# Layer-2 graph attention: steps of one key tile by 1024 queries in loops, against two key tiles by 512 queries written out

### What does this kernel compute?

```python
# second layer, h = relu(layernorm(x)), adj is 0/1, 4096 x 4096
q = einsum('nd,hdk->hnk', h, Wqs); k = einsum('nd,hdk->hnk', h, Wks); v = einsum('nd,hdk->hnk', h, Wvs)
scores = einsum('hqk,hmk->hqm', q, k) * kd ** (-0.5)
scores = scores + 0.01 * eye - 1e16 * (1.0 - maximum(adj, eye))
att = softmax(scores, axis=-1)
x = x + einsum('hqm,hmk,hko->qo', att, v, Wo)
```

### Which lines change?

An item is now one head and 512 queries: 64 items of 16 steps, and a step takes two key tiles (tile j of the first half of the keys and tile j of the second half) by 512 queries, so a step still has 1024 score columns. No engine loops over items: all 1024 steps are written out. TensorE's program goes in bursts of two steps: the quarter-array matmuls of both steps, the full score matmuls of both, and then the products with the values of the two steps that lie four steps back. The scores have three slots instead of two, the float16 parts six buffers instead of four, and the output accumulators two banks. The mask of a query block is held twice, so that one half can be loaded while the other is read, and keys are loaded as soon as an item is scored. Each item takes out its accumulators with two copies of 258 columns (before: three of up to 387).

```diff
-    NT, H, dh, N, VC, QB, QS = sh.NT, sh.H, sh.dh, sh.N, sh.VC, sh.QB, sh.QS
-    NI = sh.NB * H
-    OB = 3
-    NOB = -(-QS // OB)
-    HD = QS // 2
-    MC = 4
-    MT = NT // MC
-    LAG = 3
+    NT, H, dh, N, VC = sh.NT, sh.H, sh.dh, sh.N, sh.VC
+    QB = 512
+    QS = QB // P
+    NB = N // QB
+    NI = NB * H
+    NJ = NT // 2
+    S = NI * NJ
+    HC = N // 2
+    SLOTS = 3
+    BURST = 2
+    LAG = 4
     EB = 4
+    PB = 6
     CA = 640
-    MASK_INC = 64
+    OB = 2
+    NOB = QS // OB
+    MC = 2
+    MJ = NJ // MC
     ITEM_INC = 16 * 7
-    assert QB == 1024 and NT % EB == 0 and NI % 2 == 0
+    MASK_INC = 16 * 4
+    assert S % BURST == 0 and LAG % BURST == 0 and LAG < NJ
     with ExitStack() as ctx:
         s = Scope(nc, ctx, "at")
-        mask = s.sb("mask", [P, 2, HD, N], F16)
+        mask = s.sb("mask", [P, 2, 2, QS, HC], F16)
         ks = s.sb("ks", [P, 2, N], F16)
-        kd = s.sb("kd", [P, 2, N], F16)
+        kd = s.sb("kd", [P, 2, HC], F16)
         v = s.sb("v", [P, 2, NT * VC], F16)
         qa = s.sb("qa", [P, 2, QB], F16)
         qb = s.sb("qb", [P, 2, QB], F16)
-        e = s.sb("e", [P, EB, QB], F32)
-        phi = s.sb("phi", [P, EB, QB], F16)
-        plo = s.sb("plo", [P, EB, QB], F16)
+        e = s.sb("e", [P, EB, 2 * QB], F32)
+        phi = s.sb("phi", [P, PB, 2 * QB], F16)
+        plo = s.sb("plo", [P, PB, 2 * QB], F16)
         o = s.sb("o", [P, 2, QS, VC], F32)
         onum = s.sb("onum", [P, QS, dh], F32)
         oinv = s.sb("oinv", [P, NI, QS], F32)
         good = s.sb("good", [P, 2, NI * QS], F32)
         bad = s.sb("bad", [P, 3], F32)
         att = s.sb("att", [P, 2, QS, dh], F32)
-        psS = s.ps("psS", [P, 2, QB])
+        psS = s.ps("psS", [P, SLOTS, 2 * QB])
         psO = s.ps("psO", [P, NOB, 512])
 
-        mask_in = [s.sem(f"mask_in{m}") for m in range(MC)]
...
+            def load_keys(it):
+                k, b, h = it % 2, it // H, it % H
+                qcols, hrows = slice(b * QB, (b + 1) * QB), slice(h * dh, (h + 1) * dh)
+                parts = [(q[r:r + dh, k, :], of[hrows, qcols]) for q, of in ((qa, d.qhi), (qb, d.qlo)) for r in (0, dh)]
+                parts += [(ks[0:dh, k, :], d.khi[hrows, :]), (ks[dh:P, k, :], d.klo[hrows, :]), (kd[dh:P, k, :], d.khi[hrows, HC:N])]
                 for to, of in parts:
                     sp.dma_start(to, of).then_inc(item_in[k], 16)
+
+            def load_values(it):
+                sp.dma_start(v[:, it % 2, :], d.v[it % H]).then_inc(v_in[it % 2], 16)
+
+            for it in range(2):
+                load_keys(it)
+                load_values(it)
+            for it in range(NI):
+                k, b, h = it % 2, it // H, it % H
+                if it + 2 < NI:
+                    sp.wait_ge(scored, (it + 1) * NJ)
+                    load_keys(it + 2)
+                sp.wait_ge(att_ready, it + 1)
+                sp.dma_start(d.att[b * QB:(b + 1) * QB, h * dh:(h + 1) * dh].rearrange("(q p) d -> p q d", p=P), att[:, k]).then_inc(att_out[k], 16)
+                if it + 2 < NI:
+                    load_values(it + 2)
             for k in range(2):
+                sp.wait_ge(att_out[k], 16 * (NI // 2))
 
...
+            for b in range(NB):
+                if b > 1:
+                    pool.wait_ge(scored, (b - 1) * H * NJ)
+                for m in range(MC):
+                    cols = slice(m * MJ * P, (m + 1) * MJ * P)
+                    for r in range(2):
+                        for u in range(2):
+                            pool.dma_start(mask[r * dh:(r + 1) * dh, b % 2, u, :, cols],
+                                           maskD[b * QS:(b + 1) * QS, u * dh:(u + 1) * dh, r * HC + m * MJ * P:r * HC + (m + 1) * MJ * P]
+                                           .rearrange("q p n -> p q n")).then_inc(mask_in[b % 2][m], 16)
             spread_bad(nc, pool, bad, bad_ready, bad_spread)
+
+        def place(g):
+            it, j = g // NJ, g % NJ
+            return it, j, it % 2
 
...
+            def score_quarters(g):
+                it, j, k = place(g)
+                b = it // H
+                if g >= SLOTS:
+                    pe.wait_ge(exp_done, g - SLOTS + 1)
+                if j == 0:
+                    pe.wait_ge(item_in[k], (it // 2 + 1) * ITEM_INC)
+                if j % MJ == 0 and it % H == 0:
+                    pe.wait_ge(mask_in[b % 2][j // MJ], (b // 2 + 1) * MASK_INC)
                 for u in range(2):
+                    to = slice(u * dh, (u + 1) * dh)
+                    keys = slice(j * P + u * dh, j * P + (u + 1) * dh)
+                    for r, of in enumerate((ks, kd)):
                         rows = slice(r * dh, (r + 1) * dh)
+                        nc.tensor.matmul(psS[to, g % SLOTS, r * QB:(r + 1) * QB], of[rows, k, keys], qb[rows, k, :],
+                                         start=True, stop=False, skip_group_check=True)
                 for u in range(2):
+                    to = slice(u * dh, (u + 1) * dh)
+                    for r in range(2):
                         rows = slice(r * dh, (r + 1) * dh)
+                        nc.tensor.matmul(psS[to, g % SLOTS, r * QB:(r + 1) * QB].rearrange("p (q n) -> p q n", n=P), c.mask_ident[rows, rows],
+                                         mask[rows, b % 2, u, :, j * P:(j + 1) * P], start=False, stop=False, skip_group_check=True)
+
+            def score_whole(g):
+                it, j, k = place(g)
+                for r in range(2):
+                    kt = r * NJ + j
+                    mm = nc.tensor.matmul(psS[:, g % SLOTS, r * QB:(r + 1) * QB], ks[:, k, kt * P:(kt + 1) * P], qa[:, k, :],
+                                          start=False, stop=True, skip_group_check=True)
                 mm.then_inc(scored, 1)
 
+            def apply(g):
+                it, j, k = place(g)
+                pe.wait_ge(lo_done, g + 1)
+                if j == 0:
+                    pe.wait_ge(v_in[k], (it // 2 + 1) * 16)
                 for q in range(QS):
+                    if j == 0 and it > 0 and q % OB == 0:
+                        pe.wait_ge(o_copied, (it - 1) * NOB + q // OB + 1)
                     o_cols = psO[:, q // OB, (q % OB) * VC:(q % OB + 1) * VC]
+                    for r in range(2):
+                        kt = r * NJ + j
+                        qc = slice(r * QB + q * P, r * QB + (q + 1) * P)
+                        nc.tensor.matmul(o_cols, phi[:, g % PB, qc], v[:, k, kt * VC:(kt + 1) * VC],
+                                         start=j == 0 and r == 0 and q % OB == 0, stop=False, skip_group_check=True)
+                        mm = nc.tensor.matmul(o_cols[:, 0:dh + 1], plo[:, g % PB, qc], v[:, k, kt * VC:kt * VC + dh + 1],
+                                              start=False, stop=False, skip_group_check=True)
                 mm.then_inc(applied, 1)
 
-            def step(i, last):
-                for k in range(2):
-                    it = 2 * i + k
-                    for kt in range(NT):
-                        ahead = kt + LAG
-                        if ahead < NT:
-                            score(it, ahead, k, False)
-                        elif not (last and k == 1):
-                            if ahead == NT:
-                                begin(it + 1, 1 - k)
-                            score(it + 1, ahead - NT, 1 - k, False)
-                        apply(it, kt, k)
-
-            begin(0, 0)
-            for kt in range(LAG):
-                score(0, kt, 0, kt < 2)
-            in_pairs(pe, NI // 2, step)
+            for g in range(0, S + LAG, BURST):
+                for x in range(g, min(g + BURST, S)):
+                    score_quarters(x)
+                for x in range(g, min(g + BURST, S)):
+                    score_whole(x)
+                for x in range(max(0, g - LAG), g - LAG + BURST):
+                    apply(x)
 
         @block.scalar
         def _(act):
+            def weigh(g):
                 act.wait_ge(scored, g + 1)
+                if g >= EB:
+                    act.wait_ge(lo_done, g - EB + 1)
+                nc.scalar.activation(e[:, g % EB, :], psS[:, g % SLOTS, :], ACT.Exp, scale=scale / W_SCALE).then_inc(high_done, 1)
+                if g >= PB:
+                    act.wait_ge(applied, g - PB + 1)
+                nc.scalar.activation(phi[:, g % PB, 0:CA], psS[:, g % SLOTS, 0:CA], ACT.Exp, scale=scale / W_SCALE).then_inc(exp_done, 1)
+
+            def take_out(it):
+                act.wait_ge(applied, (it + 1) * NJ)
+                if it > 1:
+                    act.wait_ge(o_read, it - 1)
+                for b in range(NOB):
+                    nc.scalar.activation(o[:, it % 2, b * OB:(b + 1) * OB, :], psO[:, b, 0:OB * VC].rearrange("p (q c) -> p q c", c=VC), ACT.Copy).then_inc(o_copied, 1)
+
+            for g in range(S):
+                weigh(g)
+                if g >= NJ and g % NJ == LAG - 1:
+                    take_out(g // NJ - 1)
+            take_out(NI - 1)
 
```

(131 more changed lines are left out.)

### Where does the old version spend its time?

One profiled execution on the slowest core, in us unless ns is written; L12 is line 12 of the kernel. 1 busy time (PEld: TensorE's weight loads), 2 busy tenths in 40 slices (PEclk: granted clock), 3 DMA queues, 4 the chain that ended last, 5 costly groups with the idle time before them and its releaser, 6 DMA issues. The chain is left out here.

```text
span 3133.0 us, 86361 instructions
## 1 busy us (share of the span) xinstructions
PE 2892.8 (92%) x34480; PEld 1703.2 (54%) x34480; DVE 2027.4 (65%) x2874; ACT 2023.7 (65%) x2616; POOL 64.1 (2%) x105
## 2 busy tenths in 40 slices
PE   5979999987998699999899999899999989999989
PEld 2568888874443345555455555445545545555544
DVE  5543334433332588788687887777878868888854
ACT  3622222214332589898798898888988968889941
POOL 0000000001000000000000000100000000000000
PEclk9989999998999899999899999999999989999989
DMA  3056666646323723113711311722113441311245
GB/s 124 0 192 234 234 229 225 224 164 183 121 87 102 182 56 79 46 46 74 169 46 46 86 49 46 170 54 64 46 47 89 103 96 46 89 46 46 49 158 170
DMA packets 132103, 337.66 MB, mean 108 GB/s; under 512 B 44448, under 2 KB 69024, under 8 KB 113376
## 3 DMA queue, kind: packets, MB, share of 16 engines
q1 hardware_dynamic: 118784, 285.58, 30.5%
q0 software_dynamic: 13024, 47.45, 6.7%
HBM read 249.04 MB, written 83.95 MB: 106 GB/s over the span
## 5 line engine op out<-in xcount | busy, mean ns | idle before, releaser
L1737 DVE TENSOR_TENSOR at_plo<-at_e,at_phi 128x1024 f16<-128x1024 f32 x1024 | 1254.7, 1225 | 280.6 <-ACT at_phi L1703 277.3
L1701 ACT ACTIVATE at_e<-at_psS 128x1024 f32<-128x1024 f32 x1024 | 1049.7, 1025 | 308.9 <-PE at_psS L1654 308.9
L1668 PEld LDWEIGHTS at_psO<-at_v,at_phi 128*128 128x128 f16 x8192 | 722.1, 98 | 441.6 <-issue 404.8
L1668 PE MATMUL at_psO<-at_v,at_phi 128*128 128x129 f16 x8192 | 878.8, 224 | 7.2 <-ACT at_o L1719 5.5
L1669 PE MATMUL at_psO<-at_v,at_plo 128*128 128x65 f16 x8192 | 841.1, 195 | 0.0
L1669 PEld LDWEIGHTS at_psO<-at_v,at_plo 128*128 128x128 f16 x8192 | 736.6, 99 | 0.0
L1643 PE MATMUL at_psS<-at_qa,at_ks 128*128 128x512 f16 x2048 | 622.5, 386 | 114.8 <-issue 76.7
L1703 ACT ACTIVATE at_phi<-at_psS 128x640 f16<-128x640 f32 x1024 | 715.9, 699 | 0.0
L585 PE MATMUL ga_psO<-l_emx,ga_colsT 128*128 128x260 f16 x4096 | 459.1, 273 | 0.0
L1734 DVE CAST at_phi<-at_e 128x384 f16<-128x384 f32 x1024 | 363.2, 355 | 137.6 <-ACT at_e L1701 132.2
L585 PEld LDWEIGHTS ga_psO<-l_emx,ga_colsT 128*128 128x128 bf16 x4096 | 393.8, 96 | 58.0
(11 more groups left out here) (115 smaller groups left out, 1407.3 us busy)
## 6 DMA issues: line engine op xcount, KB each, us to landing
ga_rows<-in_adj SPq DMA_DIRECT2D x32, 2048.0 KB, 9.2
at_v<-v_parts SPq DMA_DIRECT2D x32, 1032.0 KB, 11.0
mask_tiles<-ga_mask SPq DMA_DIRECT2D x32, 1024.0 KB, 11.0
at_mask<-mask_tiles POOLq DMA_DIRECT2D x64, 512.0 KB, 12.4
at_ks<-k_high SPq DMA_DIRECT2D x32, 512.0 KB, 5.9
at_ks<-k_low SPq DMA_DIRECT2D x32, 512.0 KB, 7.3
at_kd<-k_high SPq DMA_DIRECT2D x32, 512.0 KB, 8.6
v_parts<-qkv_v SPq DMA_DIRECT2D x64, 129.0 KB, 2.1
```

Source lines behind the costliest of these rows:

```text
L1668: nc.tensor.matmul(o_cols, phi[:, x, qc], v[:, k, kt * VC:(kt + 1) * VC], start=first and q % OB == 0, stop=False, skip_group_check=True)
L1701: nc.scalar.activation(e[:, x, :], psS[:, par, :], ACT.Exp, scale=scale / W_SCALE).then_inc(high_done, 1)
L1737: nc.vector.tensor_tensor(plo[:, x, :], e[:, x, :], phi[:, x, :], ALU.subtract).then_inc(lo_done, 1)
```

### What were the times without the change?

| what | number |
|---|---|
| median time, three executions | 3136.7 us |
| profiled execution, its time | 3134.56 us |
| its span | 3133.0 us |
| first matmul of the attention | at 1036.23 us |
| the chain's wait for the output projection's input | from 3021.03 us |
| busy over the whole span | TensorE 92%, VectorE 65%, ScalarE 65% |
| steps 1110 to 1160 us: TensorE busy, granted clock | 50.00 of 50 us, 1.00 |
| start to start of the float32 exponential in two following steps | 1998.98 and 2000.79 us |

### What was predicted before the run?

TensorE's program was taken to bound the attention: 1741 us of steps, 26 of item ends and some 15 of start and end make about 1780 instead of 1985 us, so 2940 us, 8 times in 10 between 2890 and 3020 us.

### Faster or slower?

Faster: a run takes 7.8% less time than it did.

The kernel after takes 2887.5 us (median; 2884.14 to 2890.32), against 3133.39 us for the kernel before, measured beside it: a ratio of 0.9216, 95% interval 0.9197 to 0.9235. It is 246 us faster.

A forecast was written before the change was run, and what follows sets the result against it.

The forecast's parts named there:

- the item ends: At the 64 item ends of the attention: may cost 0.4 us each, 26 us in all.
- the step: One of 1024 attention steps on TensorE: falls from 1.79 to 1.70 us, 1741 us in all.
- The loop: TensorE's loop over pairs in the attention: writing the steps out removes stops and slow clock, about 130 us.
- the clock's share: Behind TensorE's stops at the loop rounds: the lower clock loses 3.5 us each, some 55 us for 16 rounds.
- The shape changes: Entering and leaving quarter-array matmuls: about 0.08 us each, made once per two steps by a burst.
- start and end: Start and end of the attention, with the first mask: some 15 us.
- The way to a slower kernel: Written-out code fetched too late at each of 64 items: 8 us each, 512 us, time about 3400 us.

### Why the forecast had the right causes and too small a gain

The change made the kernel 246 us faster, 3133.4 to 2887.5 us; the forecast was 2940 us, with a lower bound of 2890 us that the time missed by 2.5 us. Its causes were the right ones, and two terms of its sum were mis-sized: the item ends, booked at 26 us, cost nothing, and the step, taken at 1.70 us, was 1.68 us, which is 20 us over 1024 steps. Some 6 us more went in rounding, since its own sum gives about 2934 us.

**The main cause.** Two parts, about 111 and 139 us of the attention's 1985 us. Writing out TensorE's loop alone, in the old kernel, brought the attention to 1874 us and the whole to 3028.6 us. Making bursts of one step instead of two, in the new kernel, brought it back to 1876 us and 3032.3 us. So the written-out loop gives the first part and the burst the second. Together they make 251 us, and the attention went from 1985 to 1737 us, by 248. Of the burst's 139 us, 113 are the shorter step (1.79 to 1.68 us) and 18 the waits at the item ends that it removes.

**The loop.** The forecast put it at about 130 us: 76.7 us of stops and some 55 us of slow clock behind them, 3.5 us in each of 16 rounds. The cause was right, the clock's share too large. The 17 stops stand at 14 places, so there were 14 slow stretches. The 3.5 us were worked out from a window in which 7 of 50 us were at 1.2 GHz; but for part of such a stretch TensorE was stopped, which the stops had counted already. At one stop the clock fell while TensorE was idle, from 1166 to 1170 us, and rose again between 1175 and 1177 us. Two steps ran slow, 3.28 and 2.75 us where others took 1.79, so 2.45 us were lost. Added up from the start times of the steps behind all 14 places, this comes to about 37 us (an estimate). The kernel with TensorE's loop written out agrees: it gained 111 - 77 = 34 us beyond the stops, although it waited 7 us more at its item ends. This error alone would have made the forecast too optimistic, but the final time did not rest on it: it was summed from the new step upwards, and there the loop's costs are simply absent.

The Trainium skill, in "Runtime: NRT & Kernel Launch", section "Instruction fetch mechanics", says that prefetch is sequential and a taken branch to a page that isn't loaded stalls for a fetch. The traces agree: the old kernel had 17 stops of up to 9.3 us, and with 1024 steps written out TensorE's stops for "issue" came to 4.8 us. In the stop from 1166 to 1170 us the DMA engines moved one packet only, 0.02 MB of an instruction queue. That the stop is this fetch is read from these rows and was not tested apart; that it goes with the loop is shown.

**The shape changes.** The forecast said that entering and leaving the quarter-array matmuls costs about 0.08 us each, that a burst halves it, and that the step falls from 1.79 to 1.70 us. It fell to 1.68 us, 3.36 us per burst. In the trace of the new kernel the quarters and masks of two steps follow each other at 0.24, 0.21 and 0.22 us, the way out to the full matmuls takes 0.32 us, and the four full matmuls 0.87 us. Two old steps and one burst differ by 3.58 - 3.36 = 0.22 us: 0.10 us at the way out of the quarters, 0.09 us at the way in, and 0.03 us because the second step's quarters take 0.21 us where the first take 0.24. The forecast took 0.24 us for every quarter pass, and so made the way out too cheap and left out the third part. The missed 0.02 us per step are 20 us over 1024 steps. That the burst shortens the step is shown by the run with bursts of one: 1.79 us per step again, although every other part of the change stayed. That the time lay in the changes of shape is read from where in the burst it went.

The Trainium skill, in "TensorEngine Tiling (Array Packing)", section "Key Properties", says that a change of the tiling mode drains TensorE. The trace agrees: leaving the quarters costs 0.32 us from mask to full matmul, against 0.22 us from one quarter pass to the next.

**The item ends: the term that failed most.** The forecast charged 64 item ends with 0.4 us each, 26 us. They cost TensorE nothing: the new trace has no wait of the values for the copied accumulators. With bursts of one the same kernel waits 63 times, 17.6 us. The difference is what stands between the last values of an item and the first values of the next: in a burst of two, TensorE scores two steps there, 1.86 us from 1802.61 to 1804.47 us, and the first of ScalarE's two copies ends in that time. The second ends 0.1 us later (1803.87 to 1804.57 us for both), but its bank is needed later than the first. With one step it is 1.00 us, which is too short: at one such end the copies began at 1810.90 us, and the values waited 0.28 us and began at 1811.44 us. So a burst paid twice, and the forecast saw only half of it and booked the other half as a cost.

**The sum again.** Forecast: 1741 us of steps, 26 of item ends, 15 of start and end, 1782 us. Measured: 1024 x 1.68 = 1720, 0 and the 17 that are left of 1737 us. The attention came out 45 us shorter than forecast.

**The way to a slower kernel** was that written-out code is fetched too late while keys and masks load, for about 3400 us. The old kernel gave a reason for it: its longest stops, about 9 us, came at the three places where a mask was loading. It did not come: in the new kernel's windows with DMA busy shares of 0.73 and more TensorE's clock stayed 1.00, and it was busy more than 48 of 50 us.

**The third slot** gives nothing by itself: with bursts of one, two slots took 3028.3 us and three 3032.3 us, with intervals that overlap. But it is what a burst of two needs: with two slots and bursts of two the kernel took 3409.3 us (one execution), because TensorE waited 428 us for ScalarE in 513 places and ScalarE for TensorE in turn.

What was not separated: the tile shape, the deeper float16 buffers, the mask held twice, the two copies per item and the written-out loops of the other engines were only tried together. With bursts of one and two slots they took 3028.3 us, and the old kernel with TensorE's loop written out took 3028.6 us, so their sum is within the error of the measurement. Which of them a burst of two needs was not run.

### What carries over to other kernels?

Look for TensorE's stops with "issue" as their releaser and count them against loop rounds: here a loop body of 64 written-out steps paid for each round twice, in the stop and in the clock that fell with it. Where matmuls of different array shapes alternate, group those of one shape over two steps, and check that the scores have buffers enough: here a burst of two steps needed three, and with two it turned into a wait. The same grouping gave ScalarE a longer quiet stretch in which to copy the accumulators out.

### What did the runs show of the hardware?

At a stop of TensorE of 3.6 us at a loop round the granted clock fell to 0.50 before work began again, and the slow stretch lasted some 6 us after that. It cost 2.45 us there, and about 37 us over the 14 places with stops. Without the stops the clock stayed at 1.00 for 1700 us in the new kernel, with TensorE busy more than 48 us of every 50. Going from quarter-array matmuls to full ones and back cost about 0.10 and 0.09 us at full clock.
